# Turning the edge tiles of a graph layer on VectorE, by way of a scratch table

**Trace summary.** How to read it: one execution, slowest core, us unless ns; L and a number is a source line. 1 busy time by engine, 2 the same in 40 slices (tenths; PEclk the granted TensorE clock), 3 DMA queues, 4 the chain that set the end, 5 groups by cost and what they waited for, 6 DMA issues and landing times.

```text
span 1510.2 us, 21142 instructions
## 1 busy us (share of the span) xinstructions
PE 1499.4 (99%) x7265; PEld 1224.3 (81%) x7265; DVE 969.7 (64%) x2084; ACT 684.0 (45%) x1267; POOL 603.7 (40%) x532
## 2 busy tenths in 40 slices
PE   9999999999999999999999999999999999999999
PEld 7788888888888888888888888888888877888887
DVE  7999766556555686776565555568767746555552
ACT  5546552322323676776232232357677732232221
POOL 4764355666523000100444432334464463444221
PEclk9999999999999999999999999999999999999999
DMA  9999875555544888786654555489999984554535
GB/s 325 333 358 299 278 258 175 115 91 90 92 84 58 265 272 303 265 287 237 195 112 84 93 89 91 54 255 345 385 354 371 378 257 86 91 89 86 95 58 146
DMA packets 157734, 298.14 MB, mean 197 GB/s; under 512 B 21565, under 2 KB 21756, under 8 KB 157500
## 3 DMA queue, kind: packets, MB, share of 16 engines
q1 hardware_dynamic: 93180, 169.02, 32.6%
q0 software_dynamic: 29744, 64.57, 24.8%
q10 hardware_dynamic: 34704, 63.19, 11.4%
HBM read 136.54 MB, written 160.08 MB: 196 GB/s over the span
## 4 chain that ended last, share of the span: by engine, by line
PE 97%; DMA 1%; issue 1%; SPq 0%; DVE 0%; POOL 0%; ACT 0%
PE bank L758 14%; PE bank L760 14%; PE bank L759 14%; PE bank L746 10%; PE bank L850 7%; PE bank L848 7%; PE bank L849 7%; PE bank L828 7%; PE bank L827 7%; PE bank L829 7%; DMA rows_in<-x 0%; DMA residual<-x 0%; DMA rows_in<-node_x,sorted_src 0%; PE bank L791 0%; PE bank L810 0%
## 5 line engine op out<-in xcount | busy, mean ns | idle before, releaser
L758 PE MATMUL bank<-w_high,h_low 128*128 128x512 f32 x876 | 365.2, 417 | 0.0
L759 PE MATMUL bank<-w_low,h_high 128*128 128x512 f32 x876 | 346.1, 395 | 0.0
L760 PE MATMUL bank<-w_high,h_high 128*128 128x512 f32 x876 | 345.3, 394 | 0.0
L992 ACT ACTIVATE h_high<-h_pre 128x500 fp32r<-128x500 f32 x120 | 74.7, 622 | 450.0 <-DVE h_pre L1294 448.0
L610 POOL DMA_INDIRECT rows_in<-node_x,sorted_src x120 | 123.2, 1027 | 249.8 <-PE bank L746 173.8
L760 PEld LDWEIGHTS bank<-w_high,h_high 128*128 128x128 f32 x876 | 165.5, 189 | 39.9
L827 PE MATMUL bank<-xt_low,w_high 128*128 128x500 f32 x480 | 195.8, 408 | 1.8 <-issue 1.8
L848 PE MATMUL bank<-w_high,h_low 128*125 128x512 f32 x480 | 190.7, 397 | 0.0
L850 PE MATMUL bank<-w_high,h_high 128*125 128x512 f32 x480 | 190.0, 396 | 0.0
L759 PEld LDWEIGHTS bank<-w_low,h_high 128*128 128x128 f32 x876 | 165.4, 189 | 29.6
L849 PE MATMUL bank<-w_low,h_high 128*125 128x512 f32 x480 | 189.3, 394 | 0.0
(11 more groups left out here) (116 smaller groups left out, 2265.4 us busy)
## 6 DMA issues: line engine op xcount, KB each, us to landing
node_x<-xn ACTq DMA_DIRECT2D x237, 256.0 KB
rows_in<-node_z SPq DMA_DIRECT2D x158, 256.0 KB
node_z<-rows_out SPq DMA_DIRECT2D x142, 256.0 KB
out<-rows_out SPq DMA_DIRECT2D x79, 256.0 KB, 3.8
rows_in<-x SPq DMA_DIRECT2D x78, 256.0 KB
residual<-x SPq DMA_DIRECT2D x78, 256.0 KB, 5.3
rows_in<-node_x SPq DMA_DIRECT2D x24, 256.0 KB, 2.6
node_z<-bias_z SPq DMA_DIRECT2D x16, 256.0 KB
```

The source lines that it names most:

```text
L758: nc.tensor.matmul(psum, low[:, k, :], w_high("r", l)[:, k, :], start=(k == 0), stop=False)
L759: nc.tensor.matmul(psum, high[:, k, :], w_low("r", l)[:, k, :], start=False, stop=False)
L760: last = nc.tensor.matmul(psum, high[:, k, :], w_high("r", l)[:, k, :], start=False, stop=(k == K - 1))
```

**Starting point.**

| what | value |
|---|---|
| device time, median of 3 runs | 1505.55 us (1504.74 to 1506.71) |
| span of the profiled execution | 1510.2 us (no separate device time of this execution was recorded) |
| TensorE matmul busy | 1499.4 us, 99% |
| VectorE busy | 969.7 us, 64% |
| ScalarE busy | 684.0 us, 45% |
| GpSimd busy | 603.7 us, 40% |
| DMA over the span | 298.14 MB, 197 GB/s |
| granted TensorE clock, mean | 0.999 |

**Computes.**

```python
def _sage_conv(x, src, dst, Wp, bp, Wl, bl, Wr):
    h = jax.nn.relu(x @ Wp.T + bp)
    agg = jax.ops.segment_sum(h[src], dst, num_segments=N)
    cnt = jax.ops.segment_sum(jnp.ones((src.shape[0],), x.dtype), dst, num_segments=N)
    agg = agg / jnp.maximum(cnt, 1.0)[:, None]
    return agg @ Wl.T + bl + x @ Wr.T

h = jnp.maximum(_layernorm(x), 0.0)
# three layers, with relu and layernorm (gain g, shift be) between them
out = x + layers(h)
```

**Modification.** In each layer, tiles 0 to 7 of the edge stage are turned on TensorE as before. Tiles 8 to 39 take another way. SyncE stores the gathered rows of a tile to a scratch table in DRAM (256 KB). When the four tiles of a group are there, four DMAs load the group back so that partition block a (32 partitions) holds, for each tile and each quarter q of its rows, the 128 features from a x 128 on: a run of 512 bytes per row and block. One VectorE instruction per tile then turns the 32x32 blocks into edge_turned, which lies in two slots of xn, from where ScalarE and VectorE write xt_high and xt_low. The rows that are loaded back lie in a part of key_row. The turned tile has feature 4p + k on partition p in chunk k, so Wp, its gain and its shift are loaded in that order too, with a gain and a shift of their own (gain_p, shift_p_of), and TensorE turns tiles 0 to 7 with a column step of 4. A slot of rows_in comes free when its store has landed, no longer when TensorE has turned it.

```diff
+PE_TURNS = 8
+BLOCK = 32
+QUADS = 4
+SCRATCH = 4
...
+        row_table = nc.dram_tensor("row_table", [SCRATCH, GROUP, P, D], F32).ap()
...
+        quads = held.rearrange("p (b i) (q c) -> p b i q c", i=GROUP, q=QUADS)
+        edge_turned = xn[:, 0:2, :].rearrange("p s (k c) -> p s k c", k=K)
...
-        def edge_turns_beside(s):
-
-            first = s + 2 * GROUP
-            if s < GROUP:
-                return [[first, first + 1], [first + 1], [first + 1], []][s]
-            return [first] if first < EDGE_TILES else []
+        def edge_xt_beside(s):
+            return [s + PE_TURNS] if s + PE_TURNS < EDGE_TILES else []
...
+            def store_rows(l, t):
+
+                slot = t % IN_RING
+                sp.wait_ge(e_gathered[slot], edge_dma(l, t, IN_RING))
+                sp.dma_start(row_table[(t // GROUP) % SCRATCH, t % GROUP, :, :], rows_in[:, slot, :]
+                             ).then_inc(e_row_stored[slot], DMA)
+
+            def load_quads(l, g):
+
+                for i in range(GROUP):
+                    t = g * GROUP + i
+                    sp.wait_ge(e_row_stored[t % IN_RING], row_stored(l, t))
+                if (g - 2) * GROUP >= PE_TURNS:
+                    sp.wait_ge(e_block_turned, blocks_turned_until(l, (g - 1) * GROUP))
+                elif l == 0:
+                    sp.wait_ge(placed, EDGE_TILES)
+                else:
+                    sp.wait_ge(late_added, LATE * l)
+                    sp.wait_ge(e_block_turned, blocks_turned_until(l, PE_TURNS))
+                rows = row_table[g % SCRATCH, :, :, :].rearrange("i (q j) c -> j (i q) c", q=QUADS)
+                for a in range(QUADS):
+                    sp.dma_start(quads[a * BLOCK:(a + 1) * BLOCK, g % 2, :, :, :].rearrange("p i q c -> p (i q) c"),
+                                 rows[:, :, a * P:(a + 1) * P]).then_inc(e_quads_loaded[g % 2], DMA)
...
+                for g in (2, 3):
+                    for i in range(GROUP):
+                        store_rows(l, g * GROUP + i)
+                    load_quads(l, g)
                 sp.wait_ge(low_done["l"], K * (l + 1))
...
+                for g in range(4, GROUPS):
+                    for i in range(GROUP):
+                        store_rows(l, g * GROUP + i)
+                    load_quads(l, g)
...
             def gather(l, t):
                 slot = t % IN_RING
-                if t >= IN_RING:
-                    pool.wait_ge(turned, edge_no_of(l, t - IN_RING) + 1)
+                before = t - IN_RING
+                if 0 <= before < PE_TURNS:
+                    pool.wait_ge(turned, edge_turn_no(l, before) + 1)
+                elif before >= PE_TURNS:
+                    pool.wait_ge(e_row_stored[slot], row_stored(l, before))
...
+            def block_turn(l, t):
+
+                g, i = t // GROUP, t % GROUP
+                if t == PE_TURNS:
+                    all_xn_stored(dve, l)
+                    dve.wait_ge(turned, node_turn_no(l, product_count[l]))
+                if i == 0:
+                    dve.wait_ge(e_quads_loaded[g % 2], quads_loaded(l, g))
+                V.transpose(edge_turned[:, t % 2].rearrange("p k (q j) -> p q k j", q=QUADS),
+                            quads[:, g % 2, i].rearrange("p q (i k) -> p q k i", k=K)).then_inc(e_block_turned, 1)
...
+                block_turn(l, PE_TURNS)
                 for s in range(EDGE_TILES):
                     g, i = s // GROUP, s % GROUP
-                    for t in edge_turns_beside(s):
+                    for t in edge_xt_beside(s):
+                        if t + 1 < EDGE_TILES:
+                            block_turn(l, t + 1)
                         edge_xt_low(l, t)
```

More of the change, by code:

```diff
@@ L124, in sage_kernel @@
         shift = sb("shift", [P, K], F32)
+        gain_p = sb("gain_p", [P, K], F32)
+        shift_p_of = sb("shift_p_of", [P, K], F32)
         shift_sum = sb("shift_sum", [P, D], F32)
@@ L271, in sage_kernel @@
         e_gathered = sems("e_gathered", IN_RING)
+        e_row_stored = sems("e_row_stored", IN_RING)
+        e_quads_loaded = sems("e_quads_loaded", 2)
+        e_block_turned = sem("e_block_turned")
         e_projected = sem("e_projected")
@@ L345, in late_no_of, with pe_turns_until, node_turn_no, edge_turn_no @@
             return turned_until(l) + product_count[l] + EDGE_TILES + j
+        def pe_turns_until(l):
+            return sum(product_count[i] + PE_TURNS + late_count[i] for i in range(l))
+        def node_turn_no(l, n):
+            return pe_turns_until(l) + n
+        def edge_turn_no(l, t):
+            assert t < PE_TURNS
+            return pe_turns_until(l) + product_count[l] + t
+        def late_turn_no(l, j):
+            return pe_turns_until(l) + product_count[l] + PE_TURNS + j
+        xt_no_of_turn = []
+        for l in range(LAYERS):
+            xt_no_of_turn += [node_no(l, n) for n in range(product_count[l])]
+            xt_no_of_turn += [edge_no_of(l, t) for t in range(PE_TURNS)]
+            xt_no_of_turn += [late_no_of(l, j) for j in range(late_count[l])]
+        def row_stored(l, t):
+            return DMA * (l * (EDGE_TILES - PE_TURNS) // IN_RING + (t - PE_TURNS) // IN_RING + 1)
+        def quads_loaded(l, g):
+            first = PE_TURNS // GROUP
+            return QUADS * DMA * (l * (GROUPS - first) // 2 + (g - first) // 2 + 1)
+        def blocks_turned_until(l, t):
+            return l * (EDGE_TILES - PE_TURNS) + t - PE_TURNS
         def node_dma(l, u, ring):
@@ L429, in load_b @@
             def load_b(m, l):
-                sp.dma_start(stage[:], weights[l]["W" + m].rearrange("(k p) n -> p k n", p=P)
-                             ).then_inc(b_loaded, DMA)
+                w = weights[l]["W" + m]
+                w = w.rearrange("(p k) n -> p k n", k=K) if m == "p" else w.rearrange("(k p) n -> p k n", p=P)
+                sp.dma_start(stage[:], w).then_inc(b_loaded, DMA)
             def load_r(l):
@@ L467, in _ @@
                     all_added(sp, EDGE_TILES * l)
-                    sp.wait_ge(turned, late_no_of(l - 1, LATE - 1) + 1)
+                    sp.wait_ge(turned, late_turn_no(l - 1, LATE - 1) + 1)
                     for u in range(IN_RING):
@@ L536, in _ @@
                     load_r(l + 1)
-                    for buf, name in ((gain, "g"), (shift, "be")):
+                    for buf, name in ((gain, "g"), (shift, "be"), (gain_p, "gp"), (shift_p_of, "bep")):
                         sp.dma_start(buf[:], weights[l + 1][name]).then_inc(affine_loaded, DMA)
@@ L549, in _ @@
                     t = product_count[l] + j
-                    sp.wait_ge(turned, edge_no_of(l, EDGE_TILES - IN_RING + j) + 1)
+                    last = EDGE_TILES - IN_RING + j
+                    sp.wait_ge(e_row_stored[last % IN_RING], row_stored(l, last))
                     sp.dma_start(rows_in[:, j, :], node_x[t * P:(t + 1) * P, :]).then_inc(late_loaded[j], DMA)
@@ L556, in _ @@
                 t = product_count[LAYERS - 1] + j
-                sp.wait_ge(turned, late_no_of(LAYERS - 1, j) + 1)
+                sp.wait_ge(turned, late_turn_no(LAYERS - 1, j) + 1)
                 sp.dma_start(rows_in[:, j, :], out[t * P:(t + 1) * P, :]).then_inc(end_loaded[j], DMA)
@@ L743, in turn, with by_feature_block, by_feature_step @@
                 if c >= 2:
-                    pe.wait_ge(xt_low_done, c - 1)
+                    pe.wait_ge(xt_low_done, xt_no_of_turn[c - 2] + 1)
                 for k in range(K):
-                    last = nc.tensor.transpose(bank[c % 2][:, k * P:(k + 1) * P], rows[:, k * P:(k + 1) * P], ident[:])
+                    last = nc.tensor.transpose(bank[c % 2][:, k * P:(k + 1) * P], rows[:, k, :], ident[:])
                 last.then_inc(turned, 1)
+            def by_feature_block(rows):
+                return rows.rearrange("p (k c) -> p k c", k=K)
+            def by_feature_step(rows):
+                return rows.rearrange("p (c k) -> p k c", k=K)
             def node_turn(l, t):
@@ L751, in node_turn @@
                 pe.wait_ge(n_xn, l * NODE_TILES + u + 1)
-                turn(xn[:, u % XN_RING, :], node_no(l, t))
+                turn(by_feature_block(xn[:, u % XN_RING, :]), node_turn_no(l, t))
             def r_product(l, high, low, psum, done):
@@ L774, in late_turn @@
                 pe.wait_ge(late_loaded[j], DMA * (l + 1))
-                turn(rows_in[:, j, :], late_no_of(l, j))
+                turn(by_feature_block(rows_in[:, j, :]), late_turn_no(l, j))
             def late_product(l, j):
@@ L813, in edge_turn @@
                 pe.wait_ge(e_gathered[t % IN_RING], edge_dma(l, t, IN_RING))
-                turn(rows_in[:, t % IN_RING, :], edge_no_of(l, t))
+                turn(by_feature_step(rows_in[:, t % IN_RING, :]), edge_turn_no(l, t))
             def project(l, g, m):
@@ L882, in _ @@
                     g, i = s // GROUP, s % GROUP
-                    for t in edge_turns_beside(s):
-                        edge_turn(l, t)
```

(53 more changed lines are left out.)

**Effect.** The kernel now needs 1.8% less time.

The kernel took 1479.15 us, median of 4 runs (1474.5 to 1481.6), against 1505.51 us (1504.74 to 1506.71): a ratio of 0.9821 with a 95% interval of 0.9801 to 0.984, so 26.4 us or 1.8% less. The runs of the changed kernel lie 7.1 us apart, those of the kernel before 2.0 us. The profiled execution of the changed kernel is the slowest of its four, 1481.6 us, and what is read from its trace stands for that one.

What follows compares the result with a forecast made beforehand. The prediction took TensorE to bound the kernel, at 97% of the chain of waits. From 1505.51 us, 40 us of transposes removed gave at best about 1465; 5 us allowed for losses made 1470 us, between 1461 and 1504.

Steps and rivals of the forecast that it cites:

- the gain was put at 40 us: Edge stages: taking the transposes of 96 tiles off TensorE saves 96 x 0.42 = 40 us, all on the path.
- the losses at 5 us: Edge stages: 5 us allowed in all for the first groups of the three layers and for colliding transfers.
- the best: Whole kernel: with all 40 us of transposes gained, at best about 1465 us.
- the reading behind it: TensorE's edge step: 5.99 us between tiles' transposes, of which 24 matmuls at about 0.232 us are 5.57 us.
- a hole where VectorE waited for ScalarE: VectorE's edge step: idles of 0.56 us for xt_high and 1.28 us for the projection take the added block turn.
- 5.2 us of the engines: DMA in an edge step: 4.5 to 6.3 us needed with the added store and load, about 5.2, under 5.57.
- the way to slower: Edge-stage loads cost by the packet, DMA sets a 6.3 us step, adding 30 us: 1536 us; slower had chance 0.15.
- loads go out some five steps ahead: Edge-stage loads from the scratch table: issued some five steps ahead, so latency alone is covered.

**Why the prediction was right on the direction and 9 us short on the time.**

The prediction gave 1470 us, from 1461 to 1504, and 0.78 for faster. The kernel took 1479.15 us, 26.4 us or 1.8% less than before. That is clear of the noise but a small gain: whoever calls a change faster only from 2% on would call it the same, to which the prediction gave 0.07. The time came near by two errors that partly cancel: the gain was put at 40 us where 45.0 us came out with an eighth of the new traffic, and the losses at 5 us where they were 18.5 us.

**What TensorE gives up.** The prediction took 40 us off TensorE, the transposes of 96 tiles, all of it on the path. The cause held. With four transposes a step put back on TensorE, results unused, and everything else of the change kept, the kernel took 1504.78 us, a ratio of 0.9996 [0.9986, 1.0006] to the kernel before. This is the main cause of the measured outcome: the kernel is faster because TensorE, 97% of the chain of waits before, no longer runs these transposes. With the new transfers cut to an eighth the kernel took 1460.64 us, 45.0 us under the kernel before and 4 us under what the prediction had called the best. The edge stages there give 3 x (239.4 - 225.8) = 40.8 us, the size that was forecast, although the reading behind it was a little off: a step without transposes takes 5.50 us and not 5.57. The rest lies ahead of these stages; in layers 0 and 1 the last node step fell from 5.0 to 3.7 us, and the remainder was not followed. Some 3 us of this are not the transposes of the 96 tiles: from the end of layer 0's edge stage to the start of layer 1's it was 254.0 us (257.3 before) with these transposes put back too, and in that run this hides 2.6 us that TensorE still lost at the start of two stages.

**VectorE.** The prediction put the block turn between 0.68 and 1.20 us and into a hole where VectorE waited for ScalarE. It measured 1.10 us and sits in that hole; in most undisturbed steps VectorE still waits for TensorE, 0.55 us in the one shown. So VectorE does not bound the steady step. What the prediction did not draw from it is how little reserve is left: VectorE needs 4.82 us of a step of 5.50, so once 4 us late it stays late for about six steps, an estimate from these two figures.

**The DMA engines.** The prediction estimated that a step would need 5.2 us of the engines, under the 5.57 us that TensorE needs. Measured: a share of 0.89 of 5.50 us, 4.9 us. A 512-byte packet of the load took 38 to 49 ns in the mean of a stretch of the edge stages, against 87 to 95 ns for one of 2 KB, between price by bytes and price by packets. The engines are not full on average, and the way to slower (a step of 6.3 us set by DMA, 1536 us) did not come.

**What failed: "I allow 5 us in all for the first groups of the three layers and for transfers that collide."** That term measured 18.5 us, the distance to the kernel with an eighth of the new traffic (1479.15 - 1460.64). It has two parts, both in lateness and not in the mean load. The parts are read from the profiled execution, where they add up to 20.6 us:

- At the start of each edge stage the way through the scratch table is empty. In layer 0 the last store ahead of the first load landed 5.5 us after issue and the load 7.7 us after the last of its four DMAs went out, with the DMA engines busy 0.90. VectorE got its first tile 4.0 us later than with an eighth of the traffic in layer 0, and TensorE lost 4.3, 1.7 and 4.7 us in the three stages. The prediction held that loads go out some five steps ahead, so that latency is covered. The first group's load went out only 8 to 9 us ahead of its first turn, under two steps, and VectorE waited for it 4.3, 3.3 and 6.3 us. Even in the undisturbed middle of layer 1 the lead is 14 to 16 us, under three steps, of which the load takes 8 to 10 us until it has landed: there latency is covered, with less reserve than was forecast. Moving both groups' stores ahead of both loads made it worse, 1488.2 us.
- In layer 0 the rows arrive late once more at steps 16 to 28 of the 40 steps, one for each edge tile; TensorE lost 9.9 us there. GpSimd's last indirect add of a group landed 10.7 us after its issue, and GpSimd waited 6.4 us for that before it went on to the next group and to the gathers behind it. Without the 24 small gathers of edge counts in this stage the kernel took 1472.55 us, and its layer 0 stage 230.4 us in place of 240.1; with a buffer cleared in place of each gather it took 1470.01 us. So it is these gathers as DMAs beside the new traffic, not GpSimd's time for them. How they delay the adds is open.

Part of the loss is TensorE's clock, and it is held in the figures above. At the start of layer 0's edge stage TensorE waited 2.46 us for xt_low, and after that wait its matmuls started 0.42 us apart instead of 0.23: the granted clock had gone from 2.4 to 1.2 GHz. The same came in step 20 of that stage, after a wait of 2.9 us for xt_low. Each time 3.4 us ran at half the clock, so an estimate of 1.7 us went there beside each wait. With an eighth of the traffic the granted clock is 1.00 in the window in which the first of them falls.

The matmuls of TensorE around that wait (timeline: start, duration, instruction, idle before and its releaser):

```profile
278.68 0.39 PE L930 MATMUL bank<-w_low,h_high 128*125 128x512 f32 x1
278.91 0.39 PE L931 MATMUL bank<-w_high,h_high 128*125 128x512 f32 x1
281.76 0.75 PE L908 MATMUL bank<-xt_low,w_high 128*128 128x500 f32 x1 [2.46 <-DVE xt_low L1154]
282.31 0.62 PE L909 MATMUL bank<-xt_high,w_high 128*128 128x500 f32 x1
282.72 0.62 PE L910 MATMUL bank<-xt_high,w_low 128*128 128x500 f32 x1
```

The two stretches at the lower clock (busy by engine, clock, DMA share, GB/s):

```profile
281.82:285.23 3.41, 3.41 (x9) 2.73 (x10) 2.69 (x4) 1.61 (x3) 2.80 (x3) 0.50 0.77 173
377.40:380.80 3.40, 3.40 (x10) 2.69 (x9) 2.71 (x4) 1.71 (x3) 2.79 (x3) 0.50 0.82 139
```

The loads and stores of SyncE and the adds of GpSimd use different queues, and in layer 0 the last add of a group landed 10.2 to 10.7 us after its issue (tiles 7, 11 and 15), against 4.8 to 5.0 us with an eighth of the new traffic. The Trainium skill, "DMA: Bandwidth & Descriptors", section "Queues, rings and completion order", says that each DMA engine takes turns between the queues for which it has work, a packet at a time. The longer landing times agree with that, but no run here shows that these turns are what makes them long.

**What to carry to other kernels.**

Work taken off an engine that is busy all the time comes back in full only if what replaces it is never late; sum the mean load of the new path, then walk its first use in each stage and every queue in which a wait for landing stands ahead of other work. Count the reserve of the engine that takes the work over: one that needs 4.82 of 5.50 us keeps up, but catches up only slowly. And look for waits on "all earlier transfers have landed": a change that only adds traffic elsewhere can lengthen them.

**What was not expected of the hardware.**

The 32x32 block turn of a 128x512 tile in float32 took 1.10 us (96 instructions, 1.01 to 1.11 us), with reads at a step of four elements. The instructions beside it that write xt_low and h_pre, of nearly that size, took 0.65 to 0.74 us. The Trainium skill, "Vector Engine (DVE) Microarchitecture Reference", section "The reshape front-end and per-opcode configuration", says that the transpose sustains one element per cycle per lane. With the 0.96 GHz of the same page, that would be an estimate of 0.53 us for 512 elements; the measurement is twice that, and it decides for this form. Whether the type or the step of the reads makes it was not tried.

GpSimd's instruction for an indirect add, 1.6 to 1.7 us elsewhere, took 2.4 us in many cases where count gathers and the new traffic came together.
